# Taking out the matmuls of TensorE that write a bank nobody reads

**Trace summary.** How to read it: one execution, slowest core, us unless ns; L and a number is a source line. 1 busy time by engine, 2 the same in 40 slices (tenths; PEclk the granted TensorE clock), 3 DMA queues, 4 the chain that set the end, 5 groups by cost and what they waited for, 6 DMA issues and landing times. The chain is left out here.

```text
span 446.0 us, 12458 instructions
## 1 busy us (share of the span) xinstructions
PE 393.5 (88%) x4510; PEld 242.6 (54%) x4510; DVE 293.8 (66%) x1179; ACT 147.5 (33%) x522; POOL 185.8 (42%) x323
## 2 busy tenths in 40 slices
PE   0269999999999999799999999999999998999970
PEld 0235665565565566365565665655665664655640
DVE  4727567776778676656678676876768764676641
ACT  2323234234334333133234234233334232344220
POOL 7030243353544545315454445345453453353244
PEclk9999999899999999679999899999999996999965
DMA  8000011111120121110210111210210110110001
GB/s 271 16 10 17 24 38 29 28 38 33 35 54 24 28 54 32 29 46 5 55 28 28 49 26 30 55 28 22 54 37 20 49 39 26 47 34 22 21 18 37
DMA packets 26156, 17.13 MB, mean 38 GB/s; under 512 B 4848, under 2 KB 25328, under 8 KB 25968
## 3 DMA queue, kind: packets, MB, share of 16 engines
q1 hardware_dynamic: 26096, 16.32, 13.7%
HBM read 6.87 MB, written 4.72 MB: 26 GB/s over the span
## 5 line engine op out<-in xcount | busy, mean ns | idle before, releaser
L378 PE MATMUL bankS<-qbd,k 128*64 128x512 f32 x288 | 84.3, 667 | 4.2 <-DMA qbd<-q 2.3
L406 PEld LDWEIGHTS bankO<-vp,A 64*64 64x64 f32 x2304 | 74.3, 137 | 15.6 <-issue 15.6
L683 DVE TENSOR_TENSOR A<-bankS,cst 128x512 f32<-128x512 f32 x72 | 49.4, 686 | 49.9 <-PE bankS L378 49.8
L406 PE MATMUL bankO<-vp,A 64*64 64x17 f32 x2304 | 81.4, 210 | 0.0
L822 POOL TENSOR_TENSOR rn<-ve,minus_half 128x3 f32<-128x3 f32 x24 | 26.4, 1099 | 119.3 <-DVE ve L716 119.3
L837 POOL TENSOR_TENSOR rn<-ve,minus_half 128x3 f32<-128x3 f32 x24 | 21.7, 905 | 94.6 <-DVE ve L716 94.6
L421 PE MATMUL bankX<-bias_vd,ones_b 128*128 128x408 bf16 x206 | 40.9, 337 | 0.0
L553 ACT ACTIVATE o<-bankT 128x128 f32<-128x128 f32 x72 | 19.8, 275 | 62.9 <-PE bankT L415 61.9
L845 POOL TENSOR_SCALAR y<-h,sc,rn 128x128 f32<-128x128 f32 x72 | 38.2, 542 | 4.2 <-issue 3.8
L430 PEld LDWEIGHTS state<-vp,ktok 64*64 64x64 f32 x576 | 15.2, 133 | 43.9 <-issue 41.0
L770 DVE SCALAR_TENSOR_TENSOR tt<-o,rr,rows 128x128 f32<-128x128 f32 x72 | 21.0, 347 | 26.0 <-POOL rr L832 26.0
(11 more groups left out here) (101 smaller groups left out, 688.4 us busy)
## 6 DMA issues: line engine op xcount, KB each, us to landing
qbd<-q SPq DMA_DIRECT2D x192, 24.0 KB, 1.9
result<-y SPq DMA_DIRECT2D x48, 96.0 KB, 2.3
h<-in_txt SPq DMA_DIRECT2D x32, 96.0 KB, 2.5
pix<-in_patches SPq DMA_DIRECT2D x1, 1024.0 KB, 6.3
h<-in_txt SPq DMA_DIRECT2D x16, 64.0 KB, 2.4
rows<-in_rows SPq DMA_DIRECT2D x1, 388.0 KB, 3.4
cst<-in_constants SPq DMA_DIRECT2D x1, 356.0 KB, 7.3
wts<-in_weights SPq DMA_DIRECT2D x1, 324.0 KB, 6.6
```

The source lines that it names most:

```text
L378: mm = pe.matmul(bankS[t % 2][C * half:C * half + C, :], k[r][:, x0:x0 + C], qbd[r][:, :, x0:x0 + C], start=True, stop=True)
L406: mm = pe.matmul(nd_ps[rows_, W1E * hd:W1E * hd + W1E], A[j][rows_, hd, :], vp[r][rows_, j, hd, :], start=(first and hd == 0), stop=(hd == ...
L683: dve.tensor_tensor(A[j][:, :, :], bankS[t % 2][:, :].rearrange("p (h l) -> p h l", h=H), cst_of["mask"][:, None, :].broadcast_to([P, H, C ...
```

**Old kernel.**

- time, median of 3: 440.78 us (436.53 to 443.58)
- span of the profiled execution: 446.0 us
- PE (TensorE matmul) busy: 393.5 us, 88%
- DVE (VectorE) busy: 293.8 us, 66%
- POOL (GpSimd) busy: 185.8 us, 42%
- ACT (ScalarE) busy: 147.5 us, 33%
- L421 (`keep_clock`), PE: x206, 40.9 us busy, 337 ns each

**Computes.**

```
h = concat([tokenize(x), txt], axis=1)          # 16 x 576 x 128
xn = layernorm(h)
q, k, v = split(xn @ qkv_w.T + qkv_b); q = (elu(q)+1)/4; k = elu(k)+1
lam = 0.9 + 0.1*sigmoid(xn @ decay_w.T + decay_b)       # 8 heads
c = clip(cumsum(log(lam)), -50, 50)
num = (q*exp(c)) @ cumsum(k*exp(-c) outer v);  den = (q*exp(c)) . cumsum(k*exp(-c)) + 1e-6
o = (num/den) @ out_w.T + out_b
h = h + o * rsqrt(mean(o*o) + 1e-8) * norm_scale
y = h + layernorm(h)
```

**Change tried.** Both calls of `keep_clock` are taken out, the one of 8 matmuls behind the wait for the k exponentials (that wait stays) and the one of 2 in the h step. Nothing else changes: each wait and each other instruction stays in its place.

```diff
                 if new:
                     pe.wait_ge(s_ker, n + 1)
-                    keep_clock(KEEP)
+                    pass
                 if cur:
                     if gate_here(p, g):
                         pe.wait_ge(s_osq, TILES * c + 1)
...
                     elif g == 0 and h_here(p):
-                        keep_clock(2)
+                        pass
                         pe.wait_ge(s_himg, p + 2)
                         turn(c, r, 1)
```

**Effect.** New time over old: 1.086, so slower.

The kernel without the filler takes 478.41 us (median, 472.83 to 482.62), the one before 440.51 us measured beside it: a ratio of 1.086, with a 95% interval of 1.077 to 1.095. It is about 38 us slower, though some 35 us of matmuls are gone.

The account below looks back on a forecast made before the run. The prediction took TensorE's turn to wait for VectorE, itself behind GpSimd in gate and h steps, with new idle gaps lowering TensorE's clock. 440.8 us minus 6 for plain steps plus 30 for clock falls gave 465 us, range 436 to 500.

Parts of the forecast that it names:

- The filler was nearly free: Filler ahead of the turn: most of some 35 us of PE time should not come off the span, as the turn needs VectorE's `on`.
- A plain step gives back up to 0.7 us: Turn of chunk 1 in plain steps: without filler TensorE waits about 0.7 us; at most 0.7 us back, 6 us over eight.
- The waits cost clock: Gate and h steps: filler time turns into idle gaps, and a clock fall follows nearly every one, 30 us in all.
- 15 or 16 steps with image products: Gate and h steps, where gaps were to grow: 15 or 16 of the 24 steps, counted as 16 in the sum.
- no falls of the clock: Plain steps: the sum counted only their 6 us gain and put the clock falls behind gate and h steps.
- a fall at 1.9 us: Cost of one short clock fall: three steps took 50.26 us, the three after them 48.34 us.
- waits of 1.9 us in gate and h steps: TensorE's gaps in gate and h steps, expected to grow to about 1.9 us as the 1.4 us of filler become idle.
- the loss term: Clock falls behind nearly every gate and h step: 16 times 1.9 us, 30 us added.
- the gain: Plain steps: at most 0.7 us less each, 6 us off the span over eight of them.

**Why the prediction was right, and where its terms were off.**

**The filler was nearly free: right.** I said that most of the 35 us of TensorE time that the removed matmuls held would not come off, as the transpose behind them (`turn`, L387) waits for VectorE. At an equal clock a step has the same length with and without the eight matmuls: 15.32 and 15.27 us for a plain one (one without image products), 16.71 and 16.71 us at the full clock for one in which image products stand ahead of `attend` of chunk 2. Only in the first step that does the product of the image tokens did the filler hold up the step: it took 15.80 us with it, and 14.55 us in the run with filler in the plain steps only.

**A plain step gives back up to 0.7 us: wrong.** I let TensorE start 0.7 us sooner behind the turn and took that as the most that the step could gain, and the sum counted all of it, 6 us over eight steps. The failed step is that I didn't follow the chain on from there. It does not run through TensorE at that point. VectorE's `tt` waits for GpSimd's `rr` and starts 3.91 us into the step without filler and 3.96 us into the one with it; behind `tt` come `norm`, `cc`, ScalarE's `vp` and its copies down to `ktok`, and only then TensorE's next transposes (L440). VectorE's, ScalarE's and TensorE's timelines of the kernel without filler:

```profile
348.33 0.88 DVE L770 SCALAR_TENSOR_TENSOR tt<-o,rr,rows 128x128 f32<-128x128 f32 x3 [1.03 <-POOL rr L832]
```

```profile
349.97 0.24 ACT L585 ACTIVATE vp<-cc 128x24 f32<-128x24 f32 x1 [2.95 <-DVE cc L785]
...
350.50 0.49 ACT L590 ACTIVATE ktok<-bankX 128x384 f32<-128x384 f32 x1
```

```profile
351.14 0.52 PE L440 MATMUL bankX<-cst,xn 128*128 128x128 f32 x3 [0.60 <-ACT ktok L590]
```

and TensorE's of the kernel before, in whose step `tt` started at 269.48:

```profile
272.29 0.52 PE L440 MATMUL bankX<-cst,xn 128*128 128x128 f32 x3 [0.17 <-ACT ktok L590]
```

From `tt` to L440 it is 2.81 us in both (351.14 - 348.33 and 272.29 - 269.48). What TensorE gained at the turn went into a longer wait for `ktok`, 0.60 us where it was 0.17.

**The waits cost clock: right, and it is the main cause.** The kernel is 38 us slower because TensorE, without the filler, spends 145 us of the profiled run at 1.2 GHz, where it spent 49. It waits in front of the turn in nearly every step, mostly for 0.7 to 1.2 us and in some for up to 1.5 us, and for some 0.5 us more in front of the image products, and its granted clock falls from 2.4 to 1.2 GHz behind such waits. Four score matmuls then take 1.98 us where they take 1.08. With all 206 matmuls back but only 16 columns wide the kernel stayed slow, at 475.91 us; with the wide ones back at another place, in the waits themselves, it took 444.57 us. Over 28 executions of six kernels the time is 430.2 us plus 0.329 us for each microsecond at the low clock, within 2.7 us. The kernel without filler has 115 us more of them than the one before (the means over their executions), and that gives 37.9 us, about the whole loss.

The Trainium skill tells of another kernel with such a pattern in "TensorE: Matmul & The Clock Gate", section "A second HAM failure mode: psum-queue depth-cycling": TensorE idles briefly and often between groups of matmuls, and its clock swings between the two levels. The traces here agree, with 23 low stretches where the kernel before has 6. The section "HAM oscillation — how this bites in real kernels" of the same page of the Trainium skill counts half of the low time as loss. By that rule the 115 us more would cost 58 us, as an estimate; here the measured price is 0.329 of the low time, and the measurement decides. The likely reason is that the other engines set part of each step and don't slow down with TensorE's clock: VectorE's products behind the scores (L683) took 689 ns each without the filler and 686 with it.

**The terms.** I counted 15 or 16 steps with image products (gate steps) or with the product of the image tokens (h steps); there are 13, 6 and 7. I gave the plain steps no falls of the clock; the removal in them alone cost 20.2 us, more than the removal in the other 13 (13.4 us). I priced a fall at 1.9 us, from one of 3.4 us; most of them lasted 6.8 us, which by 0.329 is 2.2 us, and a plain step with such a fall took 17.5 us where one at the full clock takes 15.3. I guessed waits of 1.9 us in gate and h steps; they are two waits, mostly of about 0.5 and 1.15 us. So the loss term came out at 30 us instead of 38 and the gain at 6 instead of nothing, which is why the time, 478.4 us, lies 13 us above the forecast of 465.

**What to carry to other kernels.**

Work on TensorE that fills a wait can be worth more than its time: before taking it out, look at what the turn or product behind it waits for, and at the granted clock just behind the waits that are there already. Set the mean clock of each execution against its time, since the slope gives the price of a microsecond at the low clock for that kernel (here a third), and compare steps of the same kind at the same clock to see what an edit does by itself. A gain at one engine's queue counts only if the chain runs through it; follow it to the next point where the engine waits for another. Where no wait stands behind it, filler costs its time, as in the one step here that took 1.25 us longer with it.

**What the runs showed of the hardware.**

Waits of well under a microsecond, one in each plain step, are enough to bring many more falls of the clock. With the filler taken out of the plain steps alone, where TensorE then waits 0.67 to 0.72 us, the profile has 83 us at 1.2 GHz (2 x 0.091 x 455.5), against 23 to 32 us in seven executions with the filler in place. One such fall came some 2.3 us behind the end of the wait, while TensorE was busy. Outside the tail the low stretches lasted 3.4 or 6.8 us, and once each in three of the kernels 13.6 to 17.1 us, around a wait of 1.4 to 2.4 us for `issue` in the middle of the run. A long wait doesn't always bring a fall: in two other kernels, the one with the filler moved and the one with filler in the gate and h steps only, the wait at that place was 2.41 and 2.59 us and the clock stayed at 2.4 GHz. And the executions of one kernel differ with their clock: with the filler out of the plain steps one took 453.25 us at a mean clock of 0.916 and one 464.19 us at 0.889, on the same chip within one job.
